# Decays from absolute differences without a mask, channel weights split on GpSimd, and joint attention scores

## The chip, the cores and the metric

The kernel runs on all 8 cores of one Trainium2 chip, one launch. The time is device microseconds of the slowest core. Each core computes for one of four batches of 256 tokens; two cores share a batch, both compute its first four layers, and from the fifth on each computes only its own 128 tokens. Cores exchange nothing.

## What is computed

The reference is a chain of eight residual layers with width 256. The first is a mixer with a state-space scan of 48 heads (head width 64, state width 128). Cut to what matters:

```python
dt = softplus(dt + dt_bias); A = -exp(A_log)
def step(h, ins):
    x_t, B_t, C_t, dt_t = ins
    dA = jnp.exp(A * dt_t)[..., None, None]
    h = dA * h + B_t[..., :, None] * x_t[..., None, :]
    y_t = jnp.einsum('bhnp,bhn->bhp', h, C_t) + D_param[None, :, None] * x_t
    return (h, y_t)
```

The fifth is a linear attention of 16 heads of width 16, with decays `exp(-s*(i-j))` for `i >= j` between tokens of the same block and a carried key-value state between blocks. The others are two mixtures of experts with 20 experts each, a recurrent layer, two smaller mixtures of experts and a dilated attention.

## The kernel before

The program is one hand-written instruction list for each engine: the blocks `sp`, `pool`, `act`, `dve` and `pe`. Every engine works its list in order; semaphores carry the dependencies.

**The mixer** runs over `STEPS` = 12 steps. Step `n` is head group `g = n // 2` (8 heads) and token tile `c = n % 2` (128 tokens). The scan is done as a masked matrix product. For each head the sums of the log decays up to each token come as rows, repeated over all partitions, by a DMA into `RB` (`load_decays`, 512 KB a step; for step 0 TensorE makes them in PSUM, `repeated_sums`). GpSimd adds `CMASK` (-1e30 where the later token would come first; `mask`, L481). ScalarE takes `Exp` of row plus the column bias `ncum`, one head at a time (`decay`, L629), into `E`. VectorE multiplies `E` by `GT`, the products of B and C, which it has already multiplied by the lower-triangle constant `tri` (L964), and leaves `M` (L998). TensorE multiplies `M` by the tokens (L1427).

In step `n` TensorE runs, in this order: `up(u)` for the two channel units of step `n+2` (12 matmuls, L1328 to L1330), `project_z(n)` (L1381), the products with `M` (L1427), `gated_transposed(n-1)` (L1400), the state products (L1436, and L1441 when `c == 0`), the transposes `to_tokens` (L1338) and `project_out(n-1)` (L1408). The weights of `up` and `project_z` are split in a high part (`WXH`, `WZH`) and a low part (`WXL`, `WZL`). `WXH` and `WXL` have one buffer each for the two units of a step: the parts for step `n+1` can be written once `up` of step `n` has read them. ScalarE makes `WXH` (`channels_high`, L652), VectorE makes `WXL` late in the step (L1014), for the first units GpSimd does (L438). GpSimd's list for a step is: `gate(n-1)` (L474 and L479, whose result `gated_transposed(n-1)` waits for), for `c == 0` `to_end` (L457), then `skip` (L447), for `c == 0` `left_of_state` (L466), `mask(n+2)` (L486), and for `c == 1` the low part `WZL` (L514) of the next group. From step 10 on VectorE does the gates (L986, L990).

**The linear attention** takes four score groups of 32 rows for each half `g`, eight in all. For each group TensorE multiplies keys by queries (`scores`, L1598), VectorE multiplies the 128x256 result by the decays `DEC` (L1200) and TensorE multiplies the values by it (`attend`, L1606). Four score banks and four result slots are used in turn, so `scores(s+4)` waits for the multiply of `s`. The order written out in `pe` is four scores, a projection (`by_feature`), then a loop over eight groups of scores and attend. The matmuls with the carried state stand at `s == 1` and `s == 3`, the latter behind five `keep_warm` matmuls on zeros.

Of the kernel before, what the change touches and what calls it, by code (L numbers as in the profile page):

```python
# [30 lines left out]
NEG = -1e30  # L31
# [50 lines left out]
def program(nc, x, consts, last_consts, rows, cols, wx, wz, wbcdt, wout, chan, state, inw, h0, small, w3, wo3, t3,  # L82
            wu2, wd2, wu6, bu6, wd6, wg6, bd6, w5, wo5, out):
    ctx = ExitStack()
    with ctx:
# [16 lines left out]
        identb, cmaskb, zerob = sb("identb", [P, P], BF16), sb("cmaskb", [P, 4, P], BF16), sb("zerob", [P, 512], BF16)  # L102
        ones = sb("ones", [P, P])
        CMASK = sb("CMASK", [P, P])
# [17 lines left out]
        with ExitStack() as mixer_only:  # L122
# [53 lines left out]
        SCO = Y0[:, :, :].rearrange("p c (a j t) -> p (c a) j t", a=2, j=2)  # L176
# [27 lines left out]
        masks_ready, identb_ready, zeros_ready = sem("masks_ready"), sem("identb_ready"), sem("zeros_ready")  # L204
# [13 lines left out]
        ztanh_ready, zsilu_ready, masked, decay_ready, mix_ready, xd_ready, xs_ready = (  # L218
            sem(n) for n in ("ztanh_ready", "zsilu_ready", "masked", "decay_ready", "mix_ready", "xd_ready", "xs_ready"))
# [83 lines left out]
        def score_bank(s):  # L303
            return PS[(5, 6, 0, 1)[s % 4]]
# [99 lines left out]
        def _(pool):  # L404
# [32 lines left out]
            pool.wait_ge(wxh_ready, 1)  # L437
            pool.tensor_tensor(WXL[:, :, :], unit_weights(group_units(1)[0]), WXH[:, :, :].bitcast(FP32), op=ALU.subtract).then_inc(wxl_ready, 1)  # L438
# [42 lines left out]
            def mask(n):  # L481

                if n == 1:
                    pool.wait_ge(identb_ready, 2)
                pool.wait_ge(rb_loaded[n % 2], 16 * ((n + 1) // 2))
                pool.tensor_tensor(RB[:, n % 2, :, :], RB[:, n % 2, :, :], CMASK[:, :].unsqueeze(1).to_broadcast([P, GH, P]),  # L486
                                   op=ALU.add).then_inc(masked, 1)

# [10 lines left out]
            mask(1)  # L499
            for n in range(STEPS):  # L500
                if 0 < n <= POOL_GATES:
                    gate(n - 1)
                if n % NT == 0:
                    to_end(n // NT)
                skip(n)
                if n and n % NT == 0:
                    left_of_state(n // NT)
                if n + 2 < STEPS - 1:
                    mask(n + 2)
                if n % NT == NT - 1 and n + 1 < STEPS:  # L510

# [3 lines left out]
                if n + 2 == STEPS - 1:  # L515
                    mask(n + 2)
                if n == STEPS - 2:
                    distances()
# [73 lines left out]
        def _(act):  # L592
# [58 lines left out]

            def channels_high(n):  # L652

                u = group_units(n)[0]
                g = u // GC
                act.wait_ge(wx_loaded[g % 2], 16 * (g // 2 + 1))
                if n > 1:
                    act.wait_ge(up_in_psum, u)
                act.copy(WXH[:, :, :], unit_weights(u)).then_inc(wxh_ready, 1)
# [30 lines left out]
            channels_high(1)  # L690
# [16 lines left out]
            for n in range(STEPS):  # L707
# [4 lines left out]
                if n and following:  # L712
                    channels_high(n + 1)
# [116 lines left out]
            for n, (bank, dst) in enumerate(((PS[2], KP5), (PS[0], KT5), (PS[1], QT5))):  # L830
                act.wait_ge(kqvu_in_psum, n + 1)
                act.activation(dst, bank[:, 0:D], ACT.Tanh, scale=0.5).then_inc(kq_tanh_ready, 1)
            act.wait_ge(v_cleared, 1)
# [8 lines left out]
            act.wait_ge(o5_in_psum, 8)  # L842
# [39 lines left out]
        def _(dve):  # L882
# [32 lines left out]
            dve.tensor_copy(identb[:, :], ident)  # L915
            dve.tensor_scalar(CMASK[:, :], tri, 1.0, -NEG, ALU.subtract, ALU.mult).then_inc(identb_ready, 1)
            dve.wait_ge(identb_ready, 1)
            dve.tensor_copy(cmaskb[:, :, :], CMASK[:, :].unsqueeze(1).to_broadcast([P, 4, P])).then_inc(identb_ready, 1)

# [72 lines left out]
            for n in range(STEPS):  # L992
# [17 lines left out]
                following = group_units(n + 1)  # L1010
                if n and following:
# [179 lines left out]
            for j in range(2):  # L1191
                ins = dve.tensor_scalar(QP[:, :, j, :], QT5.rearrange("p (g t) -> p g t", g=2), of_head_parity[j], None, ALU.mult)
            ins.then_inc(qp_ready, 1)
# [13 lines left out]
            dve.wait_ge(o5_in_psum, 8)  # L1207
# [78 lines left out]
        def _(pe):  # L1286
# [66 lines left out]
            def repeated_sums(b):  # L1353

                pe.matmul(PS[b], identb[:, :], cmaskb[:, :, :].rearrange("p h t -> p (h t)"), start=True, stop=False, skip_group_check=True)
                for h in range(4 * b, 4 * b + 4):
                    ins = pe.matmul(PS[b][:, (h % 4) * P:(h % 4) * P + P], dA[:, 0, h:h + 1].to_broadcast([P, P]), tri,
                                    start=False, stop=h % 4 == 3, skip_group_check=True)
                ins.then_inc(sums_in_psum, 1)
# [5 lines left out]
            pe.wait_ge(identb_ready, 2)  # L1365
# [227 lines left out]
            def scores(s):  # L1593

                if s >= 4:
                    pe.wait_ge(p_ready, s - 3)
                g, rows_ = s // 4, slice(32 * (s % 4), 32 * (s % 4) + 32)
                pe.matmul(score_bank(s)[:, 0:T], KT5[rows_, g * P:g * P + P], QP[rows_, g, :, :].rearrange("p j t -> p (j t)"),  # L1598
                          start=True, stop=True).then_inc(sc_in_psum, 1)

            def attend(s):

                pe.wait_ge(p_ready, s + 1)
                o = PS[4][32 * (s % 4):32 * (s % 4) + 32, (s // 4) * P:(s // 4) * P + P]
                for j in range(2):
                    ins = pe.matmul(o, V5[:, 2 * s + j, :], SCO[:, s % 4, j, :], start=j == 0 and s < 4, stop=j == 1, skip_group_check=True)  # L1606
# [6 lines left out]
            pe.wait_ge(kq_ready, 2)  # L1613
            pe.wait_ge(qp_ready, 1)
            for s in range(4):
                scores(s)
            by_feature(PS[7], 3 * D)
            pe.wait_ge(vu_ready, 1)
            for s in range(8):
                if s + 4 < 8:  # L1620
                    scores(s + 4)
                attend(s)
                if s == 1:

                    pe.wait_ge(vu_ready, 2)
                    pe.wait_ge(kp_ready, 1)
                    for g in range(2):
                        ins = pe.matmul(PS[2][:, g * P:g * P + P], KP5[:, g * P:g * P + P], VP5[:, g * P:g * P + P], start=True, stop=True)
                    ins.then_inc(state_in_psum, 1)
                if s == 3:  # L1630
                    keep_warm(PS[3], 5)
                    pe.wait_ge(state_ready, 1)
                    pe.wait_ge(qe_ready, 1)
                    for g in range(2):
                        pe.matmul(PS[4][:, g * P:g * P + P], KVM[:, g, :], QE5[:, g * P:g * P + P], start=g == 1, stop=g == 0, skip_group_check=True)
# [157 lines left out]
```

## Time and profile before

| | us |
|---|---|
| median of 3 runs | 321.65 (319.19 to 331.61) |
| the profiled execution, its own time | 321.95 |
| its span, slowest core (core 3) | 320.1 |
| spans of the 8 cores | 311.7 to 320.1 |
| time that lies around the span | 1.85 |
| TensorE busy in the span | 290.9 |
| VectorE, ScalarE, GpSimd busy | 238.8, 171.4, 212.3 |

The mixer lies between 0 and about 140 us, its steady steps from about 31 to 122 us; the linear attention's scores lie between 265 and 276 us on core 3. Times within the span are counted from the start of the core's first instruction. A timeline row gives start, duration, engine, line, operation, out and in tiles with their shapes, the number of instructions merged, and in brackets the idle time of the engine before it and what ended it.

### The profile page before, as it was taken

The numbers are of one execution on the slowest core, as the hardware profiler recorded it, in microseconds if no ns is written. First come the engines' busy times: TensorE is split into PE (matmuls) and PEld (weight loads), VectorE is DVE, ScalarE is ACT, GpSimd is POOL, SyncE is SP. The second block draws the span as 40 slices with busy tenths as digits, with TensorE's granted clock in tenths as the row PEclk, the third lists the DMA queues.
The fourth block names the chain that finished last, engine by engine and source line by source line (L and its number), as shares of the span: only waits on it lengthen the run. The fifth ranks groups of instructions, "written<-read, shape, count | busy, mean of one in ns | idle before, by whom it ended". The sixth has DMA issues, their size and how long they took to land.

```text
span 320.1 us, 5602 instructions; the slowest of 8 cores (311.7 to 320.1 us)
## 1 busy us (share of the span) xinstructions
PE 290.9 (91%) x1838; PEld 236.2 (74%) x1838; DVE 238.8 (75%) x543; ACT 171.4 (54%) x481; POOL 212.3 (66%) x201
## 2 busy tenths in 40 slices
PE   5998849999899997998999998889999979999995
PEld 2786747888677786766999994469999965585573
DVE  4378992799999999764999987559999845337434
ACT  2397871696859766334798870256777421021120
POOL 3546788889999999556899998468999420100000
PEclk9599985999999999899999999999999999999999
DMA  6948999587766460006500000000000000000000
GB/s 151 327 164 149 234 282 260 185 266 237 228 199 247 174 232 1 0 0 209 220 2 2 1 3 1 0 0 2 2 1 3 0 0 2 0 2 0 0 3 16
DMA packets 11133, 30.46 MB, mean 95 GB/s; under 512 B 2232, under 2 KB 3168, under 8 KB 10720
## 3 DMA queue, kind: packets, MB, share of 16 engines
q1 hardware_dynamic: 11104, 30.10, 30.9%
q8 instruction: 15, 0.25, 0.3%
q14 instruction: 14, 0.11, 0.1%
HBM read 29.91 MB, written 0.18 MB: 94 GB/s over the span
## 4 chain that ended last, share of the span: by engine, by line
PE 41%; DVE 13%; POOL 4%; issue 2%; ACT 2%; POOLq 0%; DVEq 0%; ACTq 0%
PE BANKS L1491 4%; PE BANKS L1492 4%; PE BANKS L1493 4%; PE BANKS L1290 3%; PE BANKS L1658 2%; PE BANKS L1513 2%; PE BANKS L1514 2%; PE BANKS L1515 2%; PE BANKS L1305 2%; POOL rstd L411 1%; PE BANKS L1680 1%; DVE Y L986 1%; PE BANKS L1675 1%; DVE XD L1092 1%; PE BANKS L1598 1%
## 5 line engine op out<-in xcount | busy, mean ns | idle before, releaser
L522 POOL TENSOR_TENSOR UL<-WU,UH 128x512 fp32r<-128x512 f32 x40 | 51.7, 1291 | 7.1 <-ACT UH L752 4.9
L1491 PE MATMUL BANKS<-XH,UH 128*128 128x256 f32 x152 | 43.0, 283 | 0.0
L1492 PE MATMUL BANKS<-XL,UH 128*128 128x256 f32 x152 | 42.6, 280 | 0.0
L1493 PE MATMUL BANKS<-XH,UL 128*128 128x256 f32 x152 | 42.6, 280 | 0.0
L1290 PE MATMUL BANKS<-zerob 128*128 128x512 bf16 x114 | 30.6, 397 | 1.2 <-DVE zerob L911 1.2
L486 POOL TENSOR_TENSOR RBE<-RBE,CMASK 128x1024 f32<-128x1024 f32 x11 | 27.2, 2474 | 5.0 <-DMA RBE<-cum_rows 5.0
L528 POOL TENSOR_TENSOR DL<-WD,DH 128x256 fp32r<-128x256 f32 x40 | 29.6, 742 | 1.4 <-ACT DH L757 1.4
L641 ACT ACTIVATE RBE<-RBE,ncum 128x128 f32<-128x128 f32 x88 | 27.9, 389 | 3.0 <-POOL RBE L486 3.0
L1493 PEld LDWEIGHTS BANKS<-XH,UL 128*128 128x128 f32 x152 | 28.8, 189 | 0.0
L1491 PEld LDWEIGHTS BANKS<-XH,UH 128*128 128x128 f32 x152 | 28.6, 188 | 0.1
L1492 PEld LDWEIGHTS BANKS<-XL,UH 128*128 128x128 f32 x152 | 28.6, 188 | 0.0
L1112 DVE SCALAR_TENSOR_TENSOR X<-BANKS,CW,X 128x256 f32<-128x256 f32 x64 | 27.7, 475 | 0.0
L410 POOL TENSOR_SCALAR rstd<-mv 128x1 f32<-128x1 f32 (+1 forms) x14 | 3.7, 267 | 35.3 <-DVE mv L891 25.1
L1427 PEld LDWEIGHTS BANKS<-XTOK,M 128*128 128x128 f32 x192 | 24.8, 203 | 2.9 <-issue 1.2
L929 DVE SCALAR_TENSOR_TENSOR CV<-BANKS,CH,CV 128x256 f32<-128x256 f32 x60 | 24.4, 471 | 1.7 <-ACT BANKS L612 1.7
L1427 PE MATMUL BANKS<-XTOK,M 128*128 128x64 f32 x192 | 24.5, 284 | 1.1 <-DVE M L998 1.1
L752 ACT CAST UH<-WU 128x512 fp32r<-128x512 f32 x40 | 24.4, 615 | 0.0
L1408 PE MATMUL BANKS<-WO,GTR 128*128 128x256 f32 x96 | 22.9, 381 | 0.5 <-issue 0.5
L998 DVE TENSOR_TENSOR M<-RBE,GT 128x1024 f32<-128x1024 f32 x12 | 22.5, 1878 | 0.4 <-ACT RBE L641 0.4
L1513 PE MATMUL BANKS<-DH,FH 128*128 128x256 f32 x76 | 21.6, 284 | 1.2 <-DVE FL L1103 1.2
L1092 DVE SCALAR_TENSOR_TENSOR XD<-XD,BANKS 128x256 f32<-128x256 f32 x40 | 16.7, 418 | 7.2 <-ACT XD L774 4.2
L1514 PE MATMUL BANKS<-DL,FH 128*128 128x256 f32 x76 | 21.5, 283 | 0.0
(292 smaller groups left out, 798.4 us busy)
## 6 DMA issues: line engine op xcount, KB each, us to landing
RBE<-cum_rows SPq DMA_DIRECT2D x11, 512.0 KB, 5.4
WU<-in_wu SPq DMA_DIRECT2D x10, 512.0 KB, 6.5
WX<-in_wx SPq DMA_DIRECT2D x6, 512.0 KB, 7.0
WZ<-in_wz SPq DMA_DIRECT2D x6, 512.0 KB, 7.9
WO<-in_wout SPq DMA_DIRECT2D x6, 512.0 KB, 6.7
WD<-in_wd SPq DMA_DIRECT2D x10, 256.0 KB, 7.4
H<-in_h SPq DMA_DIRECT2D x6, 256.0 KB, 6.4
WX<-in_w SPq DMA_DIRECT2D x1, 1024.0 KB, 6.2
```

The source lines that it names most:

```text
L486: pool.tensor_tensor(RB[:, n % 2, :, :], RB[:, n % 2, :, :], CMASK[:, :].unsqueeze(1).to_broadcast([P, GH, P]), op=ALU.add).then_inc(maske ...
L522: pool.tensor_tensor(UL[:, n % RING, :], WU2[:, n % N2, :], UH[:, n % RING, :].bitcast(FP32), op=ALU.subtract).then_inc(ul_ready, 1)
L528: pool.tensor_tensor(DL[:, n % DRING, :], WD2[:, n % N2, :], DH[:, n % DRING, :].bitcast(FP32), op=ALU.subtract).then_inc(dl_ready, 1)
L641: ins = act.activation(E[:, c, h, :], sums, ACT.Exp, bias=ncum[:, c, g * GH + h:g * GH + h + 1])
L1112: ins = dve.scalar_tensor_tensor(X[:, t, :], PS[4 + d % 4][:, t * D:t * D + D], CW[:, e, t:t + 1], X[:, t, :], ALU.mult, ALU.add)
L1290: pe.matmul(bank, zerob[:, 0:P], zerob[:, :], start=True, stop=True)
L1427: ins = pe.matmul(PS[2][:, of_head], M[:, c, h, :], XTOK[:, g % 2, c, of_head], start=True, stop=True)
L1491: pe.matmul(to, high, XH[:, k, :], start=k == 0, stop=False)
L1492: pe.matmul(to, high, XL[:, k, :], start=False, stop=False)
L1493: ins = pe.matmul(to, low, XH[:, k, :], start=False, stop=k == KD - 1)
L1513: pe.matmul(to, FH[:, s % 3, tokens], DH[:, s % DRING, :], start=first, stop=False, skip_group_check=True)
L1514: pe.matmul(to, FH[:, s % 3, tokens], DL[:, s % DRING, :], start=False, stop=False, skip_group_check=True)
```

## The change

- `CMASK`, `identb`, `cmaskb`, the function `mask` and TensorE's matmul with the mask in `repeated_sums` are gone. `decay` waits for the DMA itself, takes `Abs` of row plus bias for each head, waits for that on its own semaphore, and then takes one `Exp` with scale -1 over all 8 heads (128x1024). Only then `decay_ready` is raised. Entries above the diagonal are finite and are multiplied by the zeros of `GT`.
- ScalarE's `channels_high` and VectorE's `WXL` are replaced by GpSimd's `channels(n+1)`, a copy and a subtraction, which stand first in GpSimd's step `n`, ahead of `gate(n-1)`.
- In the linear attention all eight scores are issued at once, those of the two halves `g` of the same rows into the two halves of one bank. VectorE multiplies four times 128x512. The second half of `QP` is made by ScalarE. The carried state is added before the scores' products, and five `keep_warm` matmuls are gone. The result slots lie in `WU2`, which no one reads by then.

```diff
+            def channels(n):
+                u = group_units(n)[0]
+                g = u // GC
+                pool.wait_ge(wx_loaded[g % 2], 16 * (g // 2 + 1))
+                if n > 1:
+                    pool.wait_ge(up_in_psum, u)
+                pool.tensor_copy(WXH[:, :, :], unit_weights(u)).then_inc(wxh_ready, 1)
+                pool.wait_ge(wxh_ready, n)
+                pool.tensor_tensor(WXL[:, :, :], unit_weights(u), WXH[:, :, :].bitcast(FP32), op=ALU.subtract).then_inc(wxl_ready, 1)
...
             for n in range(STEPS):
+                if n and group_units(n + 1):
+                    channels(n + 1)
                 if 0 < n <= POOL_GATES:
                     gate(n - 1)
...
-                if n + 2 < STEPS - 1:
-                    mask(n + 2)
...
-                    act.wait_ge(masked, n)
+                    act.wait_ge(rb_loaded[n % 2], 16 * ((n + 1) // 2))
...
-                    ins = act.activation(E[:, c, h, :], sums, ACT.Exp, bias=ncum[:, c, g * GH + h:g * GH + h + 1])
+                    ins = act.activation(E[:, c, h, :], sums, ACT.Abs, bias=ncum[:, c, g * GH + h:g * GH + h + 1])
                 if all_done:
-                    ins.then_inc(decay_ready, 1)
+                    ins.then_inc(distance_ready, 1)
+                    act.wait_ge(distance_ready, n + 1)
+                    act.activation(E[:, c, :, :], E[:, c, :, :], ACT.Exp, scale=-1.0).then_inc(decay_ready, 1)
...
-                if n and following:
-                    channels_high(n + 1)
...
-                    dve.wait_ge(wxh_ready, n + 1)
-                    dve.tensor_tensor(WXL[:, :, :], unit_weights(following[0]), WXH[:, :, :].bitcast(FP32), op=ALU.subtract).then_inc(wxl_ready, 1)
...
-            for s in range(8):
-                dve.wait_ge(sc_in_psum, s + 1)
-                if s >= 4:
-                    dve.wait_ge(o5_in_psum, s - 3)
-                dve.tensor_tensor(SCO[:, s % 4, :, :], score_bank(s)[:, 0:T].rearrange("p (j t) -> p j t", j=2),
-                                  DEC[:, 2 * s:2 * s + 2, :], op=ALU.mult).then_inc(p_ready, 1)
-                if s == 5:
+            for r in range(4):
+                dve.wait_ge(sc_in_psum, 4 + r + 1)
+                dve.tensor_tensor(SCO[:, r, :, :, :].rearrange("p g j t -> p g (j t)"), halves(score_bank(r)),
+                                  DEC_OF_ROWS[:, r, :, :], op=ALU.mult).then_inc(p_ready, 1)
+                if r == 0:
                     dve.wait_ge(state_in_psum, 1)
...
-            for s in range(4):
+            pe.wait_ge(qp_ready, 2)
+            for s in range(8):
                 scores(s)
+            pe.wait_ge(vu_ready, 2)
+            pe.wait_ge(kp_ready, 1)
+            for g in range(2):
+                ins = pe.matmul(PS[2][:, g * P:g * P + P], KP5[:, g * P:g * P + P], VP5[:, g * P:g * P + P], start=True, stop=True)
+            ins.then_inc(state_in_psum, 1)
             by_feature(PS[7], 3 * D)
...
+            pe.wait_ge(state_ready, 1)
+            pe.wait_ge(qe_ready, 1)
+            for g in range(2):
+                pe.matmul(PS[4][:, g * P:g * P + P], KVM[:, g, :], QE5[:, g * P:g * P + P], start=g == 0, stop=False, skip_group_check=True)
+            for r in range(4):
+                attend(r)
```

## Rows read from the trace of the kernel before

**Rows 1.** Spans and mean granted TensorE clock of three of the eight cores.
```profile
core 1: 315.8 us, clock 0.982
core 3: 320.1 us, clock 0.966
...
core 7: 317.1 us, clock 0.983
```

**Rows 2.** Timeline of GpSimd, core 3: mask and gate of a steady step.
```profile
74.83 2.40 POOL L486 TENSOR_TENSOR RBE<-RBE,CMASK 128x1024 f32<-128x1024 f32 x1
77.17 2.28 POOL L474 TENSOR_TENSOR Y<-Y 128x512 f32<-128x512 f32 x1
79.58 1.27 POOL L479 TENSOR_TENSOR G<-Y,SZ 128x512 f32<-128x512 f32 x1
```

**Rows 3.** Timeline of VectorE, core 3, the same step.
```profile
75.68 0.68 DVE L1031 TENSOR_TENSOR H<-BANKS,H 128x512 f32<-128x512 f32 x1
76.28 2.02 DVE L998 TENSOR_TENSOR M<-RBE,GT 128x1024 f32<-128x1024 f32 x1
...
82.21 2.52 DVE L1014 TENSOR_TENSOR WXL<-WX,WXH 128x512 fp32r<-128x512 f32 x1
```

**Rows 4.** Timeline of TensorE, core 3, over two steady steps.
```profile
75.64 0.47 PE L1328 MATMUL BANKS<-XH,WXH 128*128 128x256 f32 x1
...
77.14 0.28 PE L1330 MATMUL BANKS<-XL,WXH 128*128 128x256 f32 x1
...
78.66 1.89 PE L1427 MATMUL BANKS<-XTOK,M 128*128 128x64 f32 x16
80.91 0.66 PE L1400 MATMUL BANKS<-K,G 128*128 128x128 f32 x4 [0.36 <-POOL G L479]
...
84.88 0.36 PE L1328 MATMUL BANKS<-XH,WXH 128*128 128x256 f32 x1 [0.29 <-DVE WXL L1014]
...
90.65 0.66 PE L1400 MATMUL BANKS<-K,G 128*128 128x128 f32 x4 [0.15 <-POOL G L479]
...
94.84 0.47 PE L1328 MATMUL BANKS<-XH,WXH 128*128 128x256 f32 x1
```

**Rows 5.** Timelines of GpSimd and ScalarE, core 3: nearest rows for new instructions.
```profile
8.79 0.61 POOL L430 CAST XH<-XT 128x512 fp32r<-128x512 f32 x1 [1.45 <-ACT XT L600]
...
81.89 1.04 ACT L705 CAST WZH<-WZ 128x1024 fp32r<-128x1024 f32 x1
```

**Rows 6.** Timeline of TensorE at step 10's gate: core 0, then core 7.
```profile
120.54 0.66 PE L1400 MATMUL BANKS<-K,G 128*128 128x128 f32 x4 [1.85 <-DVE G L990]
...
124.72 0.72 PE L1400 MATMUL BANKS<-K,G 128*128 128x128 f32 x4 [1.84 <-DVE G L990]
125.23 1.92 PE L1436 MATMUL BANKS<-H,BCT 128*128 128x512 f32 x2
```

**Rows 7.** Timeline of VectorE, core 3: first gate that VectorE does itself.
```profile
123.59 2.86 DVE L986 TENSOR_TENSOR Y<-Y 128x512 f32<-128x512 f32 x1
```

**Rows 8.** Timelines: GpSimd on core 1, then GpSimd and TensorE on core 3.
```profile
27.67 2.34 POOL L486 TENSOR_TENSOR RBE<-RBE,CMASK 128x1024 f32<-128x1024 f32 x1 [4.88 <-DMA RBE<-cum_rows]
...
40.84 2.39 POOL L486 TENSOR_TENSOR RBE<-RBE,CMASK 128x1024 f32<-128x1024 f32 x1 [2.37 <-DMA RBE<-cum_rows]
...
46.67 0.77 PE L1381 MATMUL BANKS<-WZH,XH 128*128 128x512 f32 x1 [4.04 <-POOL WZL L514]
```

**Rows 9.** Timeline of all engines, core 3, in the linear attention's scores.
```profile
264.50 1.18 DVE L1192 TENSOR_SCALAR M<-XD,KL 128x256 f32<-128x256 f32 x2
265.83 0.71 PE L1598 MATMUL BANKS<-M,SZ 32*128 32x256 f32 x8 [0.51 <-DVE M L1192]
266.47 1.16 PE L1305 MATMUL BANKS<-XS,WX 128*128 128x128 f32 x8
...
268.92 0.42 DVE L1200 TENSOR_TENSOR Y<-BANKS,RBE 128x256 f32<-128x256 f32 x1 [0.90 <-PE BANKS L1606]
...
274.55 0.66 PE L1606 MATMUL BANKS<-Y 128*32 128x128 f32 x16
```

More of the change, by code:

```diff
@@ L217, in program @@
             sem(n) for n in ("z_in_psum", "y_in_psum", "s_in_psum", "i_in_psum", "g_in_psum", "o_in_psum"))
-        ztanh_ready, zsilu_ready, masked, decay_ready, mix_ready, xd_ready, xs_ready = (
-            sem(n) for n in ("ztanh_ready", "zsilu_ready", "masked", "decay_ready", "mix_ready", "xd_ready", "xs_ready"))
+        ztanh_ready, zsilu_ready, distance_ready, decay_ready, mix_ready, xd_ready, xs_ready = (
+            sem(n) for n in ("ztanh_ready", "zsilu_ready", "distance_ready", "decay_ready", "mix_ready", "xd_ready", "xs_ready"))
         y0_ready, y1_ready, y_ready, gated_ready, gtr_ready, squares_ready, h1_begun, h1_ready = (
@@ L436, in _ @@
             pool.tensor_tensor(WZL[:, :, :], WZ[:, 0, :, :], WZH[:, :, :].bitcast(FP32), op=ALU.subtract).then_inc(wzl_ready, 1)
-            pool.wait_ge(wxh_ready, 1)
-            pool.tensor_tensor(WXL[:, :, :], unit_weights(group_units(1)[0]), WXH[:, :, :].bitcast(FP32), op=ALU.subtract).then_inc(wxl_ready, 1)
+            def channels(n):
[7 more added lines that the diff above has]
+                pool.tensor_tensor(WXL[:, :, :], unit_weights(u), WXH[:, :, :].bitcast(FP32), op=ALU.subtract).then_inc(wxl_ready, 1)
+            channels(1)
             def skip(n):
@@ L479, in gate @@
                 pool.tensor_tensor(G[:, c, :], Y1[:, c, :], SZ[:, c, :], op=ALU.mult).then_inc(gated_ready, 1)
[L481 to L487, printed above, removed]
             def distances():
@@ L1190, in _ @@
             dve.wait_ge(kq_ready, 3)
-            for j in range(2):
-                ins = dve.tensor_scalar(QP[:, :, j, :], QT5.rearrange("p (g t) -> p g t", g=2), of_head_parity[j], None, ALU.mult)
-            ins.then_inc(qp_ready, 1)
+            dve.tensor_scalar(QP[:, :, 0, :], QT5.rearrange("p (g t) -> p g t", g=2), of_head_parity[0], None, ALU.mult).then_inc(qp_ready, 1)
             dve.wait_ge(dec_ready, LH // 4)
-            for s in range(8):
-                dve.wait_ge(sc_in_psum, s + 1)
-                if s >= 4:
-                    dve.wait_ge(o5_in_psum, s - 3)
-                dve.tensor_tensor(SCO[:, s % 4, :, :], score_bank(s)[:, 0:T].rearrange("p (j t) -> p j t", j=2),
-                                  DEC[:, 2 * s:2 * s + 2, :], op=ALU.mult).then_inc(p_ready, 1)
-                if s == 5:
+            for r in range(4):
[3 more added lines that the diff above has]
+                if r == 0:
                     dve.wait_ge(state_in_psum, 1)
@@ L1593, in scores, with attend @@
             def scores(s):
[L1595 to L1598, printed above, removed]
+                g, r = divmod(s, 4)
+                rows_ = slice(32 * r, 32 * r + 32)
+                pe.matmul(score_bank(r)[:, g * T:g * T + T], KT5[rows_, g * P:g * P + P], QP[rows_, g, :, :].rearrange("p j t -> p (j t)"),
                           start=True, stop=True).then_inc(sc_in_psum, 1)
[L1601 to L1606, printed above, removed]
+            def attend(r):
+                pe.wait_ge(p_ready, r + 1)
+                for g in range(2):
+                    o = PS[4][32 * r:32 * r + 32, g * P:g * P + P]
+                    for j in range(2):
+                        ins = pe.matmul(o, V5[:, 8 * g + 2 * r + j, :], SCO[:, r, g, j, :], start=False, stop=j == 1, skip_group_check=True)
                 ins.then_inc(o5_in_psum, 1)
@@ L1611, in upward_bias @@
                 pe.matmul(PS[q], ident, BU6[:, 4 * q:4 * q + 4].unsqueeze(2).to_broadcast([P, 4, P]), start=True, stop=False, skip_group_check=True)
-            pe.wait_ge(kq_ready, 2)
-            pe.wait_ge(qp_ready, 1)
-            for s in range(4):
+            pe.wait_ge(qp_ready, 2)
+            for s in range(8):
                 scores(s)
-            by_feature(PS[7], 3 * D)
[L1618 to L1635, printed above, removed]
+            pe.wait_ge(vu_ready, 2)
[3 more added lines that the diff above has]
+            ins.then_inc(state_in_psum, 1)
+            by_feature(PS[7], 3 * D)
+            pe.wait_ge(state_ready, 1)
+            pe.wait_ge(qe_ready, 1)
+            for g in range(2):
+                pe.matmul(PS[4][:, g * P:g * P + P], KVM[:, g, :], QE5[:, g * P:g * P + P], start=g == 0, stop=False, skip_group_check=True)
+            for r in range(4):
+                attend(r)
             keep_warm(PS[3], 3)
```

41 lines of the change are left out of this document (11 added, 30 removed).

## The prediction

> **What bounds the kernel now.** I read the spans of the cores first, then the timelines of GpSimd, VectorE and TensorE over the mixer's steady steps, then the waits there, and last the timeline of the linear attention.
>
> The slowest core's lead is partly an accident of its own: core 3 has 320.1 us, core 7 317.1, core 1 315.8 [rows 1]. So I make the sum for each of these cores and take the worst.
>
> In the steady steps GpSimd has no idle time, and TensorE waits for it: its transposes wait for the gate G, by 0.36 and 0.15 us [rows 4]. Two steps take 94.84 - 75.64 = 19.20 us [rows 4]. GpSimd and VectorE also hold each other up. `M` (L998) is issued at 76.28, while the mask runs until 77.2, and ends at 78.30, so it lasts 2.02 us; the gate's addition, issued at 77.17, ends at 79.45, 2.28 us, while the like L479 takes 1.27 [rows 2, 3]. VectorE's L1014 takes 2.52 us under the next mask, against 0.68 for L1031 of the same size, which reads PSUM [rows 3]. It looks as if two instructions that both read two SBUF tiles take turns, each in its whole length. So a GpSimd instruction and such a VectorE instruction cost each other time, and a step is bound by their common sum.
>
> The linear attention is bound by a ping-pong between TensorE and VectorE: scores begin at 265.83, and the last products end at 274.55 + 0.66 = 275.21 [rows 9], 9.4 us for little work.
>
> **GpSimd and the steady loop.** Taken away from a pair of steps: two masks of 2.34 us without waiting (4.7 us). Added: two copies of 128x512, which the only like row puts at 0.61 us [rows 5], and two subtractions, for which I take the 1.27 us of L479 [rows 2]. With 0.07 us between them that is 2 x 1.95 = 3.9 us. VectorE loses two subtractions, 0.68 us each bare, up to 2.52 us under a mask [rows 3]. By sums alone the pair would get shorter: GpSimd 0.8 us less, VectorE's turns 1.2 less.
>
> But the order counts. `channels(n+1)` stands ahead of `gate(n-1)` and waits until `up(n)` has read the old parts. So a ring forms: end of `up(n)`, copy, subtraction, addition, gate, transposes, rest of TensorE's step, `up(n+1)`. I work it out.
> - `up` starts at 75.64 and its result is complete at 77.14 + 0.28 = 77.42, 1.78 us later [rows 4].
> - From there GpSimd takes 0.04 + 0.61 + 0.07 + 1.23 + 1.28 + 0.13 + 1.27 = 4.63 us, and TensorE starts the transposes 0.06 later: 4.69 us. (0.13 is the distance between the end of L474 and L479 [rows 2]; no turn is lost here, since VectorE is then in the taps that read PSUM, and `M(n)` was finished before.)
> - From the transposes to the next `up` an odd step takes 84.88 - 80.91 - 0.29 = 3.68 us; I take 3.39, with `project_out` at its pitch and not stretched; an even step, with the state product, takes 94.84 - 90.65 = 4.19 us [rows 4].
> - Sum: odd 1.78 + 4.69 + 3.39 = 9.86 us, even 1.78 + 4.69 + 4.19 = 10.66 us, a pair 20.5 us against 19.2.
>
> The masks' place is thus taken by a wait. It holds in steps 1 to 8, where both `channels` and GpSimd's gate exist: 4 pairs, +1.3 each, **+5.3 us**. TensorE, which starts `M`'s products 1.24 us after `up` is complete and ends them at 3.13, then stands 4.69 - 3.13 = 1.56 us in every step. The bound below: if the gate's row were reached as now, the ring vanishes and the pair drops to the turns' sum, 17.8 us, -5.6 in all; only a copy and subtraction in no time would do that. The bound above: the copy costs like a two-input instruction of its size, 1.27, +0.66 a step, +10.6.
>
> **ScalarE.** It loses nine copies of 0.62 us and gains twelve `Exp` of 128x1024; the like row is 1.04 us [rows 5]; `Abs` I put at the price of the `Exp` in whose place it stands. `decay_ready` then comes some 5 us after the end of `up`, while `M(n+1)` can't begin before 7.8: it stands behind VectorE's work on the transposes, whose result comes at 4.69 + 0.66 [rows 4], and four instructions of 0.6 follow. Zero, covered by the ring; without the ring this would be about 1 us a step. The loads of `RB` wait for `decay_ready`, 1 us later than now, but are needed a whole step later, for the mask asked for them one step ahead of ScalarE. Zero too.
>
> A rule of the Trainium skill ("ScalarE: Activation LUTs", section "Table sets: the hidden batching unit") has abs in every table set, beside exp, so no table is loaded between them; by it this term stays zero, and were it not so, its 1.28 us a load, two a step, would give an estimated 30 us.
>
> **The start.** On cores where the first row load lands late, the mask of step 1 keeps `to_end(0)` behind it: core 1 waits 4.88 us and masks at 27.67 [rows 8]. Now ScalarE can begin when the load lands: minus 2.34 for the mask, plus about 1.1 for `Exp`, and no lost turn of `M(0)`. I take -1.8 on core 1 and 7, 0 on cores where the load is early. The mask of step 3 on core 3 waits 2.37 us, keeps `WZL` behind it, TensorE stands 4.04 us [rows 8] and then runs at half clock for about 9 us. That loss, about 6 us beyond the usual step, goes away on core 3, since `WZL` no longer stands behind a load.
>
> **Steps 9 to 11.** `gate(8)` no longer waits for anything: 0.4. VectorE's addition L986 loses 2.86 - 0.68 = 2.2 us to the last mask [rows 7, 3]; now `to_end`, `skip` and `left_of_state`, 1.0 each, take turns with `M`, L986 and L990, so about 1.5 is lost again. Together **-1.2**, between 0 and -2.5.
>
> **Linear attention.** One instruction of the two L1192 goes to ScalarE, and the scores can begin at about 265.35 (-0.5) [rows 9]. Eight of them take 2 x 0.64 = 1.3 (the first four: 266.47 - 265.83), the state products about 0.55, as the four passes of L1400 do, the projection 1.1 [rows 9, 4]. VectorE: first product from the fifth score, 266.2 to 266.9 (0.68, the 128x512 row [rows 3]); then it waits for the state product complete at 267.35, 0.42 for `KVM`; three more products at a pitch of 0.60: 269.6. TensorE is by then past the state and rows 0 to 2, and the last `attend` takes 0.6: end at 270.35 instead of 275.21. **-4.8 us**; bounds: -3.5 if the groups of `attend` don't overlap and queue up behind the projection at 0.55 each and more (today's last sixteen passes overlap, 0.66 in all [rows 9]), -5.5 if the multiplies come sooner.
>
> **The sum.** Core 1: 315.8 + 5.3 - 1.8 - 1.2 - 4.8 = 313.3. Core 3: 320.1 - 6 + 5.3 - 1.2 - 4.8 = 313.4. Core 7 had delays like core 3's, smaller, and gives about 312. With 321.95 - 320.1 = 1.85 around the span: 315.2 us, if the granted clock stays as it is. The median of before is 321.65, so this reads as about 315.
>
> **The clock.** TensorE had its granted clock at the full level (2.4 GHz) through the steady steps, whose waits were under 0.6 us. At step 10, with the same small matmuls in front (L1427, 128x64), it waits 1.85 us: core 0 stays at the full level, core 7 falls to half (1.2 GHz), and the next L1436 takes 1.92 us for two where 1.02 is the rule [rows 6]. Of the eight cores five fell there. One fall costs about 1.4 us of TensorE's path. The new loop has a wait of 1.56 us behind those same matmuls in each of eight steps, so falls must be expected: none to six on the worst core, 0 to 8.5 us. I take three, **+4.3**: 319.5 us.
>
> On this the Trainium skill ("TensorE: Matmul & The Clock Gate", section "A second HAM failure mode: psum-queue depth-cycling") says that short idles between groups of matmuls, if frequent, make the clock swing between its levels; by it the higher end would be right, 315.2 + 8.5 = 324.
>
> **Rivals.**
> - *The ring turns, the clock holds* (the 1.56 us are too short to bring a fall): 315. For it: no wait under 1 us brought a fall. 20%.
> - *No ring* (copy and subtraction run out in the shade, so that the lighter GpSimd is what counts): 19.2 falls towards 17.8 to 18.5 a pair, 315 - 5.3 - 3 to 5: about 306. Against it: the wait on `up_in_psum` in front of the gate. 7%.
> - *The ring with a fall in nearly every step*: 324; 20%.
> - *The other side*: the copy on GpSimd takes part in the turns. In odd steps `M(n+1)`, held by `WZL`, ends only 0.2 us before the copy begins; if it slips by that much, copy and subtraction lose up to 1.2 us, +1.2 in half of the steps and more when the clock falls as well, and the copy at 1.27: 319.5 + 5 + 5 = 329. It decides from 0.2 us of slip on. 8%.
> - *My forecast*, some falls: 45%.
>
> The range that holds eight in ten leaves out the case without a ring and the far side: 314 to 325.5 us. About 2% is what a measurement can tell here: faster than 315.2 us 0.2 (no ring, and half of the case in which the clock holds, a bit more for smaller terms); slower than 328.1 us 0.07; within, 0.73.
>
> **What would show it.** In the profile after: TensorE's L1400 of steps 1 to 8 waits 1.5 us or so for GpSimd's gate, a pair of steps takes 20.5 us or more, GpSimd now has idle time ended by TensorE's L1330; the granted clock in the mixer is below 1.00 in some steps of each core; score part 5 us instead of 9.4; no GpSimd wait on the row loads. I'm wrong if pairs are at 18 us; if the steady waits are there but all cores keep the full clock, 315 is right; if the copy takes other than 0.6 us, the ring moves by eight times the difference.

## The result, and the profile after

| | before | after |
|---|---|---|
| median, us | 320.72 (319.19 to 331.61, 4 runs) | 331.06 (330.63 to 331.57, 4 runs) |
| profiled execution, its own time | 321.95 | 330.63 |
| spans of the 8 cores | 311.7 to 320.1 | 315.3 to 328.9 |
| busy: TensorE, VectorE, ScalarE, GpSimd | 290.9, 238.8, 171.4, 212.3 | 292.9, 224.0, 180.5, 192.2 |

The change makes the kernel slower: the ratio is 1.036, with a 95% interval of 1.026 to 1.046. I had forecast 319.5 us, no change. VectorE and GpSimd have 15 and 20 us less to do (slowest core of each), and the kernel takes ten more. In some executions of every kernel the cores of one die or of both ran at a lower granted clock (0.90 in the mean, 0.81 in long stretches); they are left out of every comparison, a kernel with only one or two others is given without an interval, and where such an execution was the profiled one, the rows shown come from stretches at the full clock.

Spans and granted TensorE clock of three cores after (of before: [rows 1]):

```profile
core 0: 328.9 us, clock 0.948
...
core 3: 315.3 us, clock 0.998
...
core 7: 326.6 us, clock 0.951
```

Of these three, the longer a core's span, the lower its clock. Core 3 keeps the full clock and has less than its 320.1 us of before. So there are two things to read: the step that all cores share, and what the clock adds.

**The step.** GpSimd, core 3, one even step after (columns: start, duration, engine, line, operation, tiles, shapes, count, idle time before it and what ended it):

```profile
65.27 0.61 POOL L444 CAST WXH<-WX 128x512 fp32r<-128x512 f32 x1 [1.48 <-PE BANKS L1308]
65.96 1.28 POOL L446 TENSOR_TENSOR WXL<-WX,WXH 128x512 fp32r<-128x512 f32 x1
67.19 1.27 POOL L484 TENSOR_TENSOR Y<-Y 128x512 f32<-128x512 f32 x1
68.60 1.26 POOL L489 TENSOR_TENSOR G<-Y,SZ 128x512 f32<-128x512 f32 x1
```

TensorE after, first on core 3, then on core 0; L1375 are the transposes of G (before: L1400, [rows 4]), L1306 the first matmul of `up`:

```profile
60.02 0.66 PE L1375 MATMUL BANKS<-K,G 128*128 128x128 f32 x4 [1.66 <-POOL G L489]
...
63.35 0.47 PE L1306 MATMUL BANKS<-XH,WXH 128*128 128x256 f32 x1
...
69.92 0.65 PE L1375 MATMUL BANKS<-K,G 128*128 128x128 f32 x4 [1.66 <-POOL G L489]
...
80.67 0.66 PE L1375 MATMUL BANKS<-K,G 128*128 128x128 f32 x4 [1.66 <-POOL G L489]
```

```profile
61.55 0.66 PE L1375 MATMUL BANKS<-K,G 128*128 128x128 f32 x4 [1.66 <-POOL G L489]
...
73.13 1.11 PE L1375 MATMUL BANKS<-K,G 128*128 128x128 f32 x4 [1.66 <-POOL G L489]
...
85.36 0.66 PE L1375 MATMUL BANKS<-K,G 128*128 128x128 f32 x4 [1.65 <-POOL G L489]
```

GpSimd stands idle until TensorE has ended `up`, then makes the weights, the sum and the gate in a row, and TensorE waits 1.66 us for it. A pair takes 80.67 - 60.02 = 20.65 us on core 3. On core 0, with the same wait of 1.66 us, it takes 85.36 - 61.55 = 23.81.

**The clock.** Core 0 after, stretches of 1 us; columns: TensorE's busy time (instructions), granted clock, DMA share, GB/s:

```profile
61.00:62.00 1.00, 0.46 (x4) 1.00 0.00 0
62.00:63.00 1.00, 1.00 (x4) 0.75 0.00 0
...
72.00:73.00 1.00, 0.00 (x0) 0.87 0.91 358
73.00:74.00 1.00, 0.87 (x4) 0.50 0.17 61
74.00:75.00 1.00, 1.00 (x4) 0.50 0.44 53
75.00:76.00 1.00, 1.00 (x3) 0.50 0.99 188
76.00:77.00 1.00, 1.00 (x4) 0.92 1.13 111
```

In step 4 (wait up to 73.13) the clock goes from 2.4 to 1.2 GHz (1.00 to 0.50) within the wait, and is back at 2.4 in the stretch from 76 to 77. In step 3 (wait up to 61.55) it falls only after the wait has ended, between 62 and 63. I call such a stretch at 0.50 a dip, and steps 1 to 8, in which TensorE waits for GpSimd's gate, the loop. Core 0 has a dip in every step of the loop, by turns behind the wait and within it. Counting the dips over 2-us stretches from 36 to 156 us gives, beside the spans:

| core | 0 | 7 | 6 | 4 | 1 | 5 | 2 | 3 |
|---|---|---|---|---|---|---|---|---|
| dips | 9 | 8 | 7 | 5 | 3 | 3 | 1 | 0 |
| span, us | 328.9 | 326.6 | 326.6 | 323.6 | 321.1 | 317.7 | 317.3 | 315.3 |

Of the 36 dips 32 lie in the loop. Core 0 has 13.6 us more than core 3, 1.5 us a dip, and its pair with two dips takes 3.2 us more than core 3's without one. In the kernel before, four cores have one at step 10, core 3 has one there and its long stretch of the start, and three cores have none.

The length of the one wait doesn't decide alone. At step 10 after the change TensorE waits 0.90 us for the gate on cores 0, 1, 2 and 6, with a wait of 0.38 us for `M` ahead of it, and each of them has a dip there; on the other four the wait is 0.67 us, with none for `M`, and none has a dip. Core 0:

```profile
137.65 2.00 PE L1402 MATMUL BANKS<-XTOK,M 128*128 128x64 f32 x16 [0.38 <-DVE M L985]
140.55 0.72 PE L1375 MATMUL BANKS<-K,G 128*128 128x128 f32 x4 [0.90 <-DVE G L977]
```

**The linear attention**, core 3 after, timelines of TensorE and then VectorE ([rows 9] before):

```profile
264.64 1.15 PE L1572 MATMUL BANKS<-M,SZ 32*128 32x256 f32 x16 [0.16 <-DVE M L1173]
...
267.70 2.46 PE L1581 MATMUL BANKS<-WU,Y 128*32 128x128 f32 x32
```

```profile
265.88 0.69 DVE L1178 TENSOR_TENSOR WU<-BANKS,RBE 128x512 f32<-128x512 f32 x1 [1.29 <-PE BANKS L1572]
266.49 0.41 DVE L1183 TENSOR_TENSOR SZ<-BANKS,KL 128x256 f32<-128x256 f32 x1
266.82 1.88 DVE L1178 TENSOR_TENSOR WU<-BANKS,RBE 128x512 f32<-128x512 f32 x3
```

From the first score to the last product it now takes 270.16 - 264.64 = 5.52 us, against 275.21 - 265.83 = 9.38. The first product on VectorE waits for the scores (1.29 us); the other three run without a wait for TensorE.

### The profile page after: what moved, and what is told of

The parts are those of the page before. It is cut to its first block, busy times and chain, and to the rows that moved or that the text cites. A ratio compares the mean times of both kernels' runs of the same rounds, so it can differ in the third digit from the quotient of the medians.

```text
span 328.9 us, 5576 instructions; the slowest of 8 cores (315.3 to 328.9 us)
## 1 busy us (share of the span) xinstructions
PE 292.9 (89%) x1831; PEld 237.8 (72%) x1831; DVE 224.0 (68%) x527; ACT 180.5 (55%) x485; POOL 192.2 (58%) x207
## 4 chain that ended last, share of the span: by engine, by line
PE 41%; DVE 12%; POOL 4%; ACT 3%; issue 3%; POOLq 0%; DVEq 0%; ACTq 0%
PE BANKS L1466 4%; PE BANKS L1467 4%; PE BANKS L1468 4%; PE BANKS L1268 3%; PE BANKS L1625 2%; PE BANKS L1488 2%; PE BANKS L1489 2%; PE BANKS L1490 2%; PE BANKS L1283 2%; POOL rstd L410 1%; PE BANKS L1647 1%; PE BANKS L1642 1%; PE BANKS L1383 1%; PE BANKS L1411 1%; DVE XD L1074 1%
## 5 line engine op out<-in xcount | busy, mean ns | idle before, releaser
L916 DVE SCALAR_TENSOR_TENSOR CV<-BANKS,CH,CV 128x256 f32<-128x256 f32 x60 | 25.3, 478 | 16.0 <-ACT BANKS L611 16.0
L1268 PE MATMUL BANKS<-zerob 128*128 128x512 bf16 x109 | 29.2, 397 | 1.2 <-DVE zerob L902 1.2
L1383 PE MATMUL BANKS<-WO,GTR 128*128 128x256 f32 x96 | 26.5, 426 | 0.5 <-issue 0.5
L1402 PEld LDWEIGHTS BANKS<-XTOK,M 128*128 128x128 f32 x192 | 23.1, 192 | 2.5 <-DVE M L985 1.7
L1383 PEld LDWEIGHTS BANKS<-WO,GTR 128*128 128x128 f32 x96 | 20.6, 225 | 5.6 <-issue 1.0
L444 POOL CAST WXH<-WX 128x512 fp32r<-128x512 f32 x9 | 5.5, 611 | 32.0 <-PE BANKS L1308 32.0
L1402 PE MATMUL BANKS<-XTOK,M 128*128 128x64 f32 x192 | 22.9, 272 | 0.8 <-DVE M L985 0.8
L1375 PE MATMUL BANKS<-K,G 128*128 128x128 f32 x48 | 9.7, 335 | 14.5 <-POOL G L489 13.4
L608 ACT ACTIVATE CV<-BANKS,CH 128x256 f32<-128x256 f32 x20 | 11.3, 564 | 19.0 <-PE BANKS L1308 17.5
```

The costliest lines, as they stand in the source:

```text
L916: dve.scalar_tensor_tensor(conv_slot(u), unit_seen(u, tap), CH[:, u, tap:tap + 1], conv_slot(u), ALU.mult, ALU.add).then_inc(conv_done if ...
L1268: pe.matmul(bank, zerob[:, 0:P], zerob[:, :], start=True, stop=True)
L1383: ins = pe.matmul(PS[7][:, c * D:c * D + D], GTR[:, c, k * P:k * P + P], WO[:, g % 2, k, :], start=False, stop=n == STEPS - 1 and k == GC ...
L1402: ins = pe.matmul(PS[2][:, of_head], M[:, c, h, :], XTOK[:, g % 2, c, of_head], start=True, stop=True)
```

## The experiments

Pairs are distances between every second GTR of VectorE (L963), the instruction behind the transposes.

### 1. The gate ahead of the channel weights

```diff
 for n in range(STEPS):
-    if n and group_units(n + 1):
-        channels(n + 1)
     if 0 < n <= POOL_GATES:
         gate(n - 1)
+    if n and group_units(n + 1):
+        channels(n + 1)
```

> The changed kernel with two lines of GpSimd's loop exchanged: gate(n-1) first, then the channel weights of step n+1. The amount of work on every engine stays. Theory A (the ring: GpSimd waits for up(n) with the gate's two additions queued behind, and TensorE waits 1.66 us a step for the gate, in which its clock falls): TensorE's wait for G goes to under 0.3 us a step, a pair of steps takes 17.5 to 18.5 us on every core in place of 20.65 without and 23.8 with the falls, the clock stays up, and the time is 303 to 311 us, under the kernel before too. Rival B (the amount of GpSimd's work, 192 us, and its turns with VectorE, whatever the order): the wait only moves to WXL, pair at or over 20.5, 320 to 331 us. Rival C (ScalarE's longer decay, Abs and then Exp, is what TensorE or VectorE waits for): no change, 331 us, with M late behind Exp.

Measured: ratio to the kernel before 0.988 (0.979 to 0.997), 317 us, above the range of theory A and below that of rival B. TensorE's wait for G is nearly gone (0.7 us in the whole loop on core 0, where it was 13.4), and so are the dips within the loop on all cores. But the pair is 19.9 us, not 17.5 to 18.5. GpSimd on core 3, then VectorE:

```profile
59.97 2.38 POOL L515 TENSOR_TENSOR WZL<-WZ,WZH 128x1024 fp32r<-128x1024 f32 x1 [2.00 <-ACT WZH L696]
62.31 2.26 POOL L484 TENSOR_TENSOR Y<-Y 128x512 f32<-128x512 f32 x1
...
65.92 0.60 POOL L444 CAST WXH<-WX 128x512 fp32r<-128x512 f32 x1
66.61 1.27 POOL L446 TENSOR_TENSOR WXL<-WX,WXH 128x512 fp32r<-128x512 f32 x1
67.83 1.05 POOL L467 TENSOR_TENSOR XS<-XTOK,RBE 128x512 f32<-128x512 f32 x1
68.85 1.04 POOL L457 TENSOR_TENSOR XD<-XTOK,ROW 128x512 f32<-128x512 f32 x1
```

```profile
69.98 0.69 DVE L1001 TENSOR_TENSOR Y<-BANKS,XD 128x512 f32<-128x512 f32 x1 [2.57 <-POOL XD L457]
```

The wait has moved down the queue. `XD` now stands behind the weights, and VectorE waits 2.57 us for it in each even step. The ring as cause of the wait and of the dips is borne out; that nothing else would wait is refuted.

### 2. The channel weights last in the step

The same two lines behind `left_of_state`, ahead of `WZL`.

> The changed kernel with the channel weights of step n+1 at the end of GpSimd's step: behind the gate, the skip, the sums to the end and the left of the state, ahead only of WZL in odd steps. With the channels just behind the gate, the pair was 19.9 us: VectorE waited 2.57 us for XD in each even step, with 1.9 us of channel weights ahead of XD in GpSimd's queue. Theory A2 (two queues of waiters behind the channel weights, the gate with 1.66 us of wait and then the skip with up to 2.57; the amount of work itself fits): the wait for XD shrinks to about 0.7 us, the pair falls to 18.3 to 18.9 us, time 308 to 313 us. Rival B (GpSimd's amount of work and its turns with VectorE): the pair stays at 19.5 to 20 us and some other output of GpSimd (WXL or WZL) is waited for instead, 315 us or over.

Measured: 313.9 us, ratio 0.973 (0.968 to 0.977). The pair is 18.95 us (core 3, GTR at 58.48 and 77.42 us). The waits of core 3 between 50 and 110 us are now (columns: waited for, us in all, times, longest):

```profile
PE BANKS L1306 <- POOL WXL L446: 1.4, 3, 0.5
...
PE BANKS L1375 <- POOL G L489: 0.5, 3, 0.2
```

The wait for `XD` has shrunk to 0.7 us as forecast; there is a new one of 0.5 us for `WXL` in every second step, and the time is 1 us over the range. With every instruction of the change on the engine where the change put it, a later place in one queue gives 17 us back. GpSimd's amount of work is not the cause of these; 3 us stay against the kernel without the channels part (310.7 us, experiment 4).

### 3. Two buffers: the order kept, the wait taken away

```diff
-        WXH, WXL = (sb(n, [P, KD, STEP_UNITS * P], FP32R) for n in ("WXH", "WXL"))
+        WXH, WXL = (sb(n, [P, 2, KD, STEP_UNITS * P], FP32R) for n in ("WXH", "WXL"))
...
-    if n > 1:
-        pool.wait_ge(up_in_psum, u)
+    if n > 2:
+        pool.wait_ge(up_in_psum, u - STEP_UNITS)
```

> The changed kernel with its order as it is, the channel weights ahead of the gate in GpSimd's queue, but two buffers for WXH and WXL, so that the weights of step n+1 wait for up(n-1) in place of up(n). The amount of work and its order stay; only the wait of the ring goes. Theory A: GpSimd makes the weights in its idle time before up(n) ends (1.5 and 3.1 us were idle there), the gate no longer hangs on up(n), TensorE waits under 0.5 us a step, the pair is 18.3 to 19.9 us and the clock stays up: 309 to 316 us. Rival E (it is the 1.9 us of work ahead of the gate in the queue, not the wait for the buffer): the pair stays over 20.3 us and the clock keeps falling, 325 us or over.

Measured: 321.8 us, ratio 1.000 (0.997 to 1.004), a clear miss of both theories. GpSimd on core 3, then TensorE:

```profile
65.21 1.62 POOL L444 CAST WXH<-WX 128x512 fp32r<-128x512 f32 x1
66.90 1.27 POOL L446 TENSOR_TENSOR WXL<-WX,WXH 128x512 fp32r<-128x512 f32 x1
68.13 1.27 POOL L484 TENSOR_TENSOR Y<-Y 128x512 f32<-128x512 f32 x1
69.53 1.27 POOL L489 TENSOR_TENSOR G<-Y,SZ 128x512 f32<-128x512 f32 x1
```

```profile
70.85 0.66 PE L1376 MATMUL BANKS<-K,G 128*128 128x128 f32 x4 [2.08 <-POOL G L489]
```

GpSimd no longer waits for `up(n)`, yet TensorE waits 2.08 us in even steps and, past the first, not at all in odd ones. Ahead of the weights stands `WZL`, which waits for ScalarE; the weights follow it, and the gate comes after both. The pair is 20.1 us where no dip falls into it (GTR at 60.31 and 80.43), against 18.3 in the good order (experiment 4) and 20.65 in the change. So of the 2.35 us that a pair has grown against the good order, only 0.5 is the wait for `up`. The other 1.8 stay with the weights on GpSimd between `WZL` and the gate; 0.65 of them stay even with the weights last (18.95 in experiment 2), so the place in the queue accounts for about 1.2. What the wait for `up` does is to spread idle time over every step: the eight cores have 14 dips here, one or two each, against 32 in the loop of the change, and the time is 9 us shorter.

### 4. One part at a time

The decay part alone, put into the kernel before:

> The kernel before with the decay part alone: no mask on GpSimd, VectorE or TensorE, Abs for each head and one Exp on ScalarE. The channel weights keep their old places (high part ScalarE, low part VectorE) and the scores of the linear attention are as before. Theory A: the mask's 8 to 9 additions of about 2.3 us leave GpSimd, so the gate comes earlier and nothing new is waited for; core 3's stall behind the row loads stays away: 311 to 317 us. Rival C (the second pass of ScalarE, 1.06 us a step, makes the mixer late): 321 us or over, with VectorE's M waiting for the decay by over 1 us a step.

Measured: 313.9 us (one execution), all cores 309.0 to 312.1. The pair is 18.3 us (core 5: 57.12 to 75.45). No engine waits for the decay in the steady steps. ScalarE's longer work does show elsewhere: `up` now waits for `XTOK`, ScalarE's copy of the tokens, by 0.4 us in every second step, which it didn't before (waits of core 5 between 55 and 110 us; columns as in experiment 2):

```profile
PE BANKS L1311 <- ACT XTOK L611: 1.2, 3, 0.4
```

That ScalarE's second pass is what makes `XTOK` late is likely but not shown. Of ScalarE after the change, core 0 (the whole span; before, L641 had the same 389 ns):

```profile
L640 ACT ACTIVATE RBE<-RBE,ncum 128x128 f32<-128x128 f32 x88 | 27.9, 391 | 0.0
L644 ACT ACTIVATE RBE<-RBE 128x1024 f32<-128x1024 f32 x12 | 12.7, 1057 | 0.4
```

Abs costs what Exp did (391 ns), twelve Exp of 1.06 us come on top, and 0.4 us of idle time lie ahead of all twelve together. The rule of the Trainium skill on which I leant ("ScalarE: Activation LUTs", section "Table sets: the hidden batching unit"), abs being in every set, is in agreement with these rows: 0.4 us ahead of twelve instructions leave no room for a load between Abs and Exp.

The scores alone:

> The kernel before with the linear attention's part alone: eight scores of two groups into four banks, four products on VectorE in place of eight, four attends. Theory A: this part has nothing to do with the loss and gives 4.2 us, the difference of the two traces from the start of the layer to the last of the attends: 315.5 to 318 us. Rival: the gain is given back in the experts' stage, whose weights are loaded and split on their own schedule: 319 to 321 us.

Measured: 316.8 us, ratio 0.988 (0.982 to 0.993), that is 4.0 us, as much as the layer itself gets shorter (3.9 us on core 3 after the change). So nothing is given back later.

The channels alone, masks kept:

> The kernel before with the channels part alone: GpSimd makes both parts ahead of its gate, its masks stay, ScalarE and VectorE are rid of the weights. Theory A: the ring is there with the mask's 2.3 us a step added to GpSimd's work; the pair is 20.65 us or over (GpSimd's work 15.4 us a pair and 4.6 of masks leave under 1 us of slack), the clock falls at the waits on several cores, and the time is 329 to 345 us. Rival B2 (in the kernel before the ScalarE and VectorE time set free is worth more than the wait): 315 to 322 us.

Measured: 336.2 us, ratio 1.042 (1.034 to 1.050). TensorE, core 4:

```profile
64.71 0.66 PE L1396 MATMUL BANKS<-K,G 128*128 128x128 f32 x4 [1.67 <-POOL G L490]
...
71.44 0.47 PE L1377 MATMUL BANKS<-WZH,XH 128*128 128x512 f32 x1 [1.62 <-POOL WZL L527]
```

The ring is there as in the change (1.67 us in the first of these rows, 1.1 to 2.5 over all cores and steps), and with the masks still in the queue `WZL` is late too; a pair takes 22.1 us on core 0 where no dip falls into it (transposes at 50.85 and 72.94). The part costs 14 us here and 20 on top of the two good parts, so the costs don't simply add; why is open.

The change without its channels part:

> The changed kernel with its channels part alone undone: high part of the channel weights on ScalarE and low part on VectorE as before; decays without a mask and joint scores as in the change. Theory A: the two good parts add up, 313.9 us with the decays alone less the 2.6 to 4.2 us of the joint scores: 309.5 to 311.5 us, with a pair of 18.3 us as in the decays alone. So the channels part alone is the whole loss, 20 us. Rival: the parts share a gain (both only bring all cores to the end of the stage together): 312.5 to 314 us.

Measured: 310.7 us, ratio 0.962 (0.957 to 0.968), inside the range. This is the fastest kernel of the study, 11 to 12 us under the kernel before (by the medians and by the ratio) and 20.3 under the change. TensorE waits for GpSimd's gate 0.8 us in four steps together on core 3, and no core has a dip in the loop.

### 5. The clock

Six matmuls on zeros ahead of each wait for the gate, in steps 1 to 8:

```diff
 if n:
+    if units:
+        if n > 1:
+            pe.wait_ge(gtr_ready, n - 1)
+        keep_warm(PS[6], 6)
     gated_transposed(n - 1)
```

> The changed kernel with the order as it is, and six matmuls of 512 columns on zeros added on TensorE into the free bank 6, ahead of the wait for the gated tokens in steps 1 to 8. They add nothing to the output. Theory A (1.66 us of wait each step in the ring, and what lies above the ring's 20.65 us a pair is the clock, lost anew at each wait): the granted clock stays at 1 through steps 1 to 8 on all cores, the pair is 20.65 us on core 0 too in place of 23.8, all cores lie within 3 us, and the time is 315 to 320 us. Rival D (cores 0, 6 and 7 are slow for a cause that is not the wait, such as the whole die's state): they stay at 23 to 24 us a pair with clock 0.5 stretches, and the time stays at 328 to 332 us, or rises by the added matmuls.

Measured: 319.6 us (one execution), cores 315.1 to 317.7. TensorE, core 0:

```profile
68.27 1.46 PE L1268 MATMUL BANKS<-zerob 128*128 128x512 bf16 x6
...
70.10 0.66 PE L1375 MATMUL BANKS<-K,G 128*128 128x128 f32 x4 [0.38 <-POOL G L489]
```

The pair is 20.66 us on core 0 too (60.89 to 81.55), as on core 3 after the change, and no core has a dip in the loop. GpSimd is as late as before; TensorE only doesn't idle in the meantime. So the 11.5 us from 331.1 to 319.6 are the clock's, without an interval since this kernel has one execution, and what lies above the 310.7 us of the kernel without the channels part, 8.9 us, is mainly the longer pair: 4 x (20.66 - 18.3) = 9.4.

Two matmuls in place of six:

> The changed kernel with two matmuls on zeros in place of six ahead of each of the eight waits for the gate: they take about 0.49 us of the 1.66 us (six took 1.46 us), so that about 1.2 us a step stays idle. Theory A1 (the price is a matter of how much of the wait stays): the falls stay on some cores and fewer steps, 321 to 328 us. Rival G (it takes nearly all of the wait to make the clock fall): no falls, all cores within 3 us, 319 to 320.5 us. Rival H (the length of the idle hardly matters): 330 us or over, as without them.

Measured: 320.7 us (one execution), just above the range of rival G, which comes nearest: all cores in 314.2 to 318.9. TensorE, core 0:

```profile
80.56 0.59 PE L1268 MATMUL BANKS<-zerob 128*128 128x512 bf16 x2
...
82.40 0.66 PE L1375 MATMUL BANKS<-K,G 128*128 128x128 f32 x4 [1.24 <-POOL G L489]
```

In the profiled execution, with 1.24 us of idle left in each wait, one core (core 1) has a dip in the loop, at its first wait. What in the zeros does it is not separated: they shorten the idle time, and they also put work on TensorE right ahead of it. No kernel here shortens the wait without adding work.

Six matmuls in the even steps only:

> The changed kernel with the six matmuls on zeros ahead of the wait for the gate in even steps only (2, 4, 6, 8), so that the waits of 1.7 us in the odd steps stay. Theory A (each wait makes its own fall of the clock, 1.4 to 1.7 us each): up to four falls are left, at the odd steps, on the worst core; 319.6 us of the kernel with all of them plus 4 times 1.5: 324 to 327 us, worst core's pair 22.2 us. Rival F (a fall comes only where the step ahead of it has itself been lengthened by one, so that breaking every second one ends them all): no falls, pair 20.65 us on all cores, 319 to 321 us.

Measured: five executions of 320.5 to 322.2 us; ratio 0.998 (0.994 to 1.002). Theory A falls: the waits of the odd steps are as long as ever, and no core has more than one dip in the profiled execution (six cores have one, three of them at the first step). Rival F is nearer, though single dips remain.

Six matmuls in steps 1 to 4, none in 5 to 8:

> The changed kernel with the six matmuls on zeros ahead of the wait for the gate in steps 1 to 4, none in steps 5 to 8. As with the even steps alone (320.5 to 322.2 us, at most one fall on a core at its four open waits), four of eight waits stay open, but here they follow one another. Theory F2 (a fall lengthens its step and the next uncovered wait then falls again, so that falls come in rows): on some cores three or four falls in a row, the worst core 3 to 6 us above the 319.6 us of the kernel with all waits covered, 322 to 326 us. Rival I (each open wait has the same small chance whatever lay ahead, and what made eight in the changed kernel is their number alone): at most one fall on a core, 320 to 322 us, as with the even steps.

Measured: 325.2 and 326.1 us. Again four waits are open, now in a row. Spans of the first execution, and TensorE's transposes first on core 1 and then on core 3:

```profile
core 1: 323.4 us, clock 0.968
...
core 3: 318.2 us, clock 0.984
```

```profile
79.94 0.66 PE L1375 MATMUL BANKS<-K,G 128*128 128x128 f32 x4 [1.67 <-POOL G L489]
91.52 1.12 PE L1375 MATMUL BANKS<-K,G 128*128 128x128 f32 x4 [1.66 <-POOL G L489]
103.73 0.66 PE L1375 MATMUL BANKS<-K,G 128*128 128x128 f32 x4 [1.66 <-POOL G L489]
115.31 1.11 PE L1375 MATMUL BANKS<-K,G 128*128 128x128 f32 x4 [1.66 <-POOL G L489]
```

```profile
81.11 0.66 PE L1375 MATMUL BANKS<-K,G 128*128 128x128 f32 x4 [1.66 <-POOL G L489]
...
111.66 0.66 PE L1375 MATMUL BANKS<-K,G 128*128 128x128 f32 x4 [1.67 <-POOL G L489]
```

Cores 1 and 6 have a dip at all four open waits (35.4 us for three steps against 30.6), three cores have one, and three none in the loop, with waits equal to two hundredths of a microsecond. The second execution has three cores of 323.0 to 324.3 us, while in none of the five with every second wait covered does a core exceed 320.4. So dips come in rows, as theory F2 has it. The change itself shows the same: behind a step with a dip the next wait brought one in 24 of 27 cases, behind a step without in 5 of 29. Cores that differ from one another would give such a count too, but the even steps speak against that alone: six of eight cores had a dip there, and none a second. What lets a row begin on one core and not on the next, and what ends it (it ended three times in the change, and after one dip on three cores here), stays open.

## Why the prediction was wrong

- *The ring* was right: wait of 1.56 us a step forecast, 1.66 measured; pair 20.5, measured 20.65; copy 0.61, subtraction 1.28, addition 1.27 as taken. Its sum, +5.3 us, was too small. I multiplied the difference of a steady pair by four; on core 0, though, the gates 0 to 7 took only 65.97 us before (37.17 to 103.14), since the first step has 8.3 us and not 9.6, against 71.94 on core 3 after (40.00 to 111.94), and gate 0 itself comes 1.3 us later there. That makes +7.3 on such a core.
- *ScalarE at zero* was right for the change, where the ring covers it. Without the ring I had it at about 1 us a step; experiment 4 shows a wait for its `XTOK` of 0.4 us in every second step.
- *The start*: -1.8 on cores 1 and 7, measured -1.3 and -1.5 (first GTR at 41.28 and 40.06 before, 39.96 and 38.52 after). Core 3's stall went, but some of its 6 us had been won back in the steps behind it.
- *Steps 9 to 11*: -1.2 taken, -2.3 on core 3 (gates 7 to 11, 30.83 to 28.57 us), within its bounds.
- *Linear attention*: -4.8 taken; 4.0 by the ratio of the scores alone, 3.9 of it between first score and last product.
- *The sum without dips* was 315.2. The kernel with all waits covered has 319.6, of which the added matmuls cost about 1 (step 8 takes 10.2 us there against 8.9 on core 3 after the change). So this sum was some 3 us too low: two from the ring, most of one from the linear attention; the rest I haven't separated.
- *The clock* is the step that failed. The price of a fall was near, 1.4 us against 1.5 to 1.6. The count was not: "none to six on the worst core", three taken, +4.3. The worst core has nine, eight of them in the loop, and the clock costs 11.5 us. I took a frequency from step 10 of before [rows 6], where such a wait comes once, and spread it over eight steps as if each drew its lot afresh. The rows of dips in experiment 5 show that they don't. And I took the middle of my range, while the time is that of the worst of eight cores, so that one core with a full row of dips sets it. What spoke for the holding clock, that no wait under 1 us brought a fall, fails too: at step 10 waits of 0.90 us, behind waits of 0.38, brought one on four cores.

The rival "a fall in nearly every step", to which I gave 20%, is what happened. It too stood on the low sum: 318.6 and 12 make 330.6, where it said 324. The rule of the Trainium skill behind it ("TensorE: Matmul & The Clock Gate", section "A second HAM failure mode: psum-queue depth-cycling"), that frequent short idles between groups of matmuls make the clock swing, agrees with the trace of core 0: 1.00, 0.50 and back in each step. Cores 2 and 3, with the same waits of 1.66 us, kept 1.00 through the loop.

The rival in which the copy takes turns with VectorE didn't come about in the change (611 ns in all nine), but its mechanism exists: in experiment 3 the copy that began at 65.21 under VectorE's `M` (63.95, 2.41 us) took 1.62 us.

## What to carry to other kernels

When work moves to a less busy engine, its place in that engine's queue counts more than its length: put it behind all that others wait for, then look again at what is now last. Where a loop gets a TensorE wait of a microsecond or two per step, price the clock at every step on the worst core, not by an average, and test it cheaply with a few matmuls on zeros inside the wait; if the time drops, the wait should be removed and not only covered, since the covered kernel still carried 9 us. Judge a bundle of edits part by part: here two were worth 11 to 12 us together, and the third cost 20 on top of them.

## What was not expected of the hardware

- The same wait of 1.66 us lowered the clock in every step on one core and in none on another, in one execution. Dips come in rows: with four open waits in succession, two cores had four each; with the same number of open waits in alternate steps, no core had more than one. One profiled execution stands behind each count.
- Two matmuls of 512 columns, 0.59 us in a wait of about 1.8, did nearly as well as six of 1.46 us: 320.7 against 319.6 us, one execution each.
- A copy with one SBUF input on GpSimd that began under a VectorE instruction with two took 1.62 us in place of 0.61, as those with two inputs get longer (2.26 in place of 1.27).
